# A decoder layer on eight cores: the order of the pieces on every engine is written anew

**Profiler page.** One profiled execution on the slowest core, in us unless ns is written; L12 is line 12 of the kernel. 1 busy time (PEld: TensorE's weight loads), 2 busy tenths in 40 slices (PEclk: granted clock), 3 DMA queues, 4 the chain that ended last, 5 costly groups with the idle time before them and its releaser, 6 DMA issues.

```text
span 448.8 us, 7413 instructions; the slowest of 8 cores (443.9 to 448.8 us)
## 1 busy us (share of the span) xinstructions
PE 415.3 (93%) x2448; PEld 225.5 (50%) x2448; DVE 325.3 (72%) x724; ACT 291.2 (65%) x630; POOL 218.3 (49%) x248
## 2 busy tenths in 40 slices
PE   3979999999999999999999868989999999999990
PEld 1344564554744744644645544433434566667640
DVE  1664776467757575378576989988899558998984
ACT  4468958647677575327555382468989988778741
POOL 9131442372134045034333433275585998678852
PEclk9997888888888888889999989999999999999997
DMA  7740670204451431301102014001400000000002
GB/s 187 213 117 6 184 198 3 82 25 101 155 150 37 140 89 29 96 1 48 48 0 55 11 43 90 3 23 50 130 1 3 0 1 1 1 1 0 4 1 93
DMA packets 15698, 27.20 MB, mean 61 GB/s; under 512 B 2856, under 2 KB 7336, under 8 KB 15532
## 3 DMA queue, kind: packets, MB, share of 16 engines
q1 hardware_dynamic: 15660, 26.72, 21.4%
HBM read 22.50 MB, written 1.05 MB: 52 GB/s over the span
## 4 chain that ended last, share of the span: by engine, by line
PE 75%; DVE 14%; DMA 3%; issue 3%; ACT 2%; POOL 2%; SPq 0%; POOLq 0%; DVEq 0%; ACTq 0%
PE bank L352 27%; PE bank L448 8%; PE bank L1420 8%; PE bank L412 6%; PE bank L1435 4%; PE bank L1084 4%; DVE c_mx L1248 3%; PE bank L363 3%; PE bank L396 3%; PE bank L1075 3%; PE bank L1057 2%; PE bank L1099 2%; PE bank L382 2%; DMA r_stage<-in_w_kv 2%; PE bank L432 2%
## 5 line engine op out<-in xcount | busy, mean ns | idle before, releaser
L352 PE MATMUL bank<-r_w,r_x_parts 128*128 128x512 f16 x504 | 133.1, 423 | 0.0
L352 PEld LDWEIGHTS bank<-r_w,r_x_parts 128*128 128x128 f16 x504 | 52.6, 106 | 66.8 <-issue 51.4
L448 PE MATMUL bank<-r_wo,r_out_t 128*128 128x512 f16 x192 | 52.3, 408 | 0.0
L1230 POOL TENSOR_TENSOR r_v<-r_scores,r_v 128x512 f16<-128x512 f32 x32 | 38.4, 1214 | 27.8 <-ACT r_scores L1166 27.4
L557 POOL TENSOR_TENSOR a_rno<-a_ssq,a_neg_half 128x8 f32<-128x8 f32 x16 | 27.1, 1691 | 43.9 <-DVE a_ssq L623 43.8
L1248 DVE TENSOR_REDUCE c_mx<-bank 128x1 f32<-128x512 f32 x64 | 41.3, 682 | 5.7 <-PE bank L1057 5.7
L576 POOL TENSOR_TENSOR a_ari<-a_ass,a_neg_half 128x4 f32<-128x4 f32 x16 | 17.9, 1122 | 48.6 <-DVE a_ass L653 48.6
L1166 ACT ACTIVATE r_scores<-bank 128x512 f32<-128x512 f32 x64 | 37.3, 601 | 3.4 <-PE bank L1075 3.4
L597 DVE SCALAR_TENSOR_TENSOR r_w<-r_stage,r_w 128x256 f16<-128x256 f32 x64 | 32.1, 551 | 7.8 <-ACT r_w L468 7.7
L412 PE MATMUL bank<-r_v,r_scores 128*128 128x128 f32 x256 | 36.7, 305 | 0.6 <-ACT r_scores L512 0.6
L412 PEld LDWEIGHTS bank<-r_v,r_scores 128*128 128x128 f32 x256 | 35.5, 219 | 2.6 <-issue 1.2
(11 more groups left out here) (176 smaller groups left out, 857.1 us busy)
## 6 DMA issues: line engine op xcount, KB each, us to landing
r_stage<-in_w_qg SPq DMA_DIRECT2D x16, 384.0 KB, 4.9
r_stage<-in_w_kv SPq DMA_DIRECT2D x16, 384.0 KB, 4.3
r_stage<-in_w_o SPq DMA_DIRECT2D x16, 256.0 KB, 3.2
r_stacks<-r_ctx SPq DMA_DIRECT2D x48, 32.0 KB, 2.2
r_wo<-in_down_scales SPq DMA_DIRECT2D x1, 1408.0 KB, 7.3
xs<-in_x SPq DMA_DIRECT2D x2, 512.0 KB, 6.1
r_ctx<-in_ctx SPq DMA_DIRECT2D x4, 256.0 KB, 3.6
out<-r_stage SPq DMA_DIRECT2D x4, 256.0 KB, 2.2
```

The lines of the kernel that those rows point to most:

```text
L352: ins = nc.tensor.matmul(pp[t][:], xT[a][:, kt, b * T + t * P:b * T + (t + 1) * P], w[k % 2][:, c, kt, kind * 512:(kind + 1) * 512], start ...
L448: ins = nc.tensor.matmul(y[t][:], oT[:, op, h, t * P:(t + 1) * P], wo[k % 2][:, wp, h, :], start=(begins and h == 0 and n == 0), stop=(END ...
L1230: nc.gpsimd.tensor_tensor(w_lo[:, n, :], wgt[:, h % 2, lt, :], w_hi[:, n, :], ALU.subtract).then_inc(s_wlo, 1)
```

**Starting point.**

- time, median of 3 runs: 451.06 us (450.31 to 452.49)
- the profiled execution: span of its slowest core: 448.8 us
- spans of the eight cores: 443.9 to 448.8 us
- TensorE busy: 415.3 us (93%), 2448 matmuls
- VectorE busy: 325.3 us (72%)
- ScalarE busy: 291.2 us (65%)
- GpSimd busy: 218.3 us (49%)
- mean granted TensorE clock, slowest core: 0.915
- moved by DMA: 27.20 MB

**Computes.**

```python
# x, ctx: (16, 256, 512)
x = layernorm(x + attn(x, Wqg, Wkv, Wo, ls_iaw, ls_hws))   # 16 heads, DK 64, DV 128
x = layernorm(x + xattn(x, ctx, ctx, gamma))               # 8 heads, over the channel axis
x = layernorm(x + ffn(x, gate_up_packed, gate_up_scales, down_packed, down_scales))

def attn(tokens, ...):
    qg = split_heads(tokens @ Wqg); kv = split_heads(tokens @ Wkv)
    q, gates = qg[..., :64], qg[..., 64:]
    k, v = kv[..., :64], kv[..., 64:]
    q, k, v = l2norm(q), l2norm(k), l2norm(v)
    attn = square(relu(1 - r * (1 - q @ k.T)))             # r = 1 / (exp(ls_iaw) + 1)
    out = tanh_norm(attn @ v) * tanh(silu(gates)) * exp(ls_hws)
    return out @ Wo

def xattn(q, k, v, gamma):      # (B, 256, 512) seen as 8 heads of 32 rows
    return gamma * (softmax(qh.T @ kh / sqrt(32)) applied to vh)

def ffn(x, ...):                # FP4 weights, one scale for 128 inputs, I = 1408
    gate, up = x @ dequant(gate_up)
    y = (silu(gate) * up) @ dequant(down).T
    return y / rms(y)
```

**Modification.** Every engine's list is another order of the same pieces. x of the second batch is loaded early and transposed between the slices of the first step (before: behind them). Sixteen waits are written between pieces of the lists, on counts of semaphores that other engines raise. The output projection now raises one semaphore for each tile of rows at its last head, in every step; the residual waits for its own tile alone, and the two readers of that semaphore that are new (the copy of the transposed output, the split of the output weights) wait for the projection that last read their target.

The diff, cut to its core; the lists of GpSimd and the middle of the others are left out.

```diff
--- before.py
+++ after.py
@@ -214,7 +214,7 @@
     s_o = sem("output_split")
     s_tro = sem("output_transposed")
     s_oT = sem("oT_ready")
-    s_y = sem("y_ready")
+    s_po = [sem(f"output_projected{t}") for t in range(TT)]
     s_z = sem("residual_added")
     s_st = sem("row_stats")
     s_mv = sem("row_moments")
@@ -232,6 +232,7 @@
     ENDS = [i == S - 1 or ORDER[i + 1][1] != ORDER[i][1] for i in range(S)]
     RESIDUALS = [sum(ENDS[:i]) for i in range(S + 1)]
     assert ENDS[S - 3] and ORDER[S - 3][1] == 0
+    LAST_OF = {k: max(i for i in range(S) if ORDER[i][0] == k) for k in range(NG)}
     LAST = {b: max(i for i in range(S) if ORDER[i][1] == b) for b in range(B)}
 
 
@@ -448,8 +449,8 @@
                 ins = nc.tensor.matmul(y[t][:], oT[:, op, h, t * P:(t + 1) * P], wo[k % 2][:, wp, h, :],
                                        start=(begins and h == 0 and n == 0),
                                        stop=(ENDS[u] and h == HG - 1 and n == 2))
-            if ENDS[u] and t == TT - 1 and h == HG - 1:
-                ins.then_inc(s_y, 1)
+            if h == HG - 1:
+                ins.then_inc(s_po[t], 1)
 
         return (broadcast_ls, transpose_scales, transpose_x, project, project_slice, transpose_qk, scores, aggregate,
                 transpose_o, project_out)
@@ -464,6 +465,10 @@
 
         def split(n):
             act.wait_ge(s_stage[n % STAGES], 16 * (n // STAGES + 1))
+            kind, i, _, _ = ALL_STAGES[n]
+            if kind == "wo" and i % HG == 0 and i >= 2 * HG:
+                for t in range(TT):
+                    act.wait_ge(s_po[t], LAST_OF[i // HG - 2] + 1)
             for src, dst in stage_pieces(*ALL_STAGES[n], n):
                 ins = nc.scalar.activation(dst[HI], src, ACT.Copy, scale=WS)
             ins.then_inc(s_whi, 1)
@@ -535,6 +540,7 @@
 
         def copy_oT(u, t):
             act.wait_ge(s_tro, TT * u + t + 1)
+            after(act, s_po[t], u)
             nc.scalar.activation(oT[:].rearrange("p a h t -> p (a h) t")[:, :, t * P:(t + 1) * P],
                                  tr16.rearrange("p (j t) -> p j t", t=P), ACT.Copy).then_inc(s_oT, 1)
 
@@ -611,6 +617,7 @@
 
         def copy_oT(u, t):
             dve.wait_ge(s_tro, TT * u + t + 1)
+            after(dve, s_po[t], u)
             nc.vector.tensor_copy(oT[:].rearrange("p a h t -> p (a h) t")[:, :, t * P:(t + 1) * P],
                                   tr16.rearrange("p (j t) -> p j t", t=P)).then_inc(s_oT, 1)
 
@@ -681,9 +688,9 @@
 
         def residual(u):
             b = ORDER[u][1]
-            dve.wait_ge(s_y, RESIDUALS[u] + 1)
             after(dve, s_z, TT * RESIDUALS[u])
             for t in range(TT):
+                dve.wait_ge(s_po[t], u + 1)
                 nc.vector.scalar_tensor_tensor(out=xs[:, b, t, :], in0=y[t][:], scalar=1.0 / (WS * WS),
                                                in1=xs[:, b, t, :], op0=ALU.mult, op1=ALU.add).then_inc(s_z, 1)
 
@@ -722,6 +729,8 @@
                 aggregate_norm, aggregate_scale, output, residual, row_variance, layernorm)
 
     phase = Phase(sync, tensor, scalar, gpsimd, vector)
+    phase.s_pp, phase.s_qkT, phase.s_sim, phase.s_ssq = s_pp, s_qkT, s_sim, s_ssq
+    phase.s_tro = s_tro
     phase.S, phase.TT, phase.z_all = S, TT, TT * RESIDUALS[S]
     phase.s_silu, phase.s_rel, phase.s_ags, phase.s_oT = s_silu, s_rel, s_ags, s_oT
     phase.s_z, phase.s_x1, phase.s_wlo, phase.stages = s_z, s_x1, s_wlo, len(ALL_STAGES)
@@ order of SyncE @@
-            self_load_x(0); self_load_weights(0); self_load_ls(); self_load_weights(1); self_load_weights(2)
-            self_load_weights(3); cross_load_gamma(); self_load_weights(4); self_load_weights(5)
-            self_load_scales(); self_load_weights(6); self_load_weights(7); self_load_x(1)
-            self_load_weights(8); self_load_weights(10); self_load_weights(11); self_load_weights(9)
-            self_load_weights(12); self_load_weights(13); self_load_weights(14); self_load_weights(15)
...
+            self_load_weights(0); self_load_scales(); self_load_weights(2); self_load_weights(1)
+            self_load_x(0); cross_load_gamma(); self_load_ls(); self_load_x(1); self_load_weights(3)
+            cross_load_ctx(0); cross_load_ctx(1); self_load_weights(4); self_load_weights(5)
+            self_load_weights(6); self_load_weights(7); cross_stack_ctx(0, 0); self_load_weights(8)
+            cross_stack_ctx(1, 0); self_load_weights(9); self_load_weights(10); cross_stack_ctx(1, 1)
+            self_load_weights(11); cross_stack_ctx(0, 1); self_load_weights(12); self_load_weights(13)
...
@@ order of TensorE, start @@
-            self_transpose_x(0, 0); self_broadcast_ls(); self_transpose_x(0, 1); self_project_slice(2, 0, 0)
-            self_project_slice(2, 1, 0); self_project_slice(0, 0, 0); self_project_slice(1, 1, 0)
-            self_project_slice(0, 1, 0); self_project_slice(1, 0, 0); self_project_slice(2, 0, 1)
-            self_project_slice(0, 1, 1); self_project_slice(1, 1, 1); self_project_slice(2, 1, 1)
-            self_project_slice(0, 0, 1); self_project_slice(1, 0, 1); self_project_slice(0, 1, 2)
-            self_project_slice(2, 0, 2); self_project_slice(2, 1, 2); self_project_slice(0, 0, 2)
-            self_project_slice(1, 0, 2); self_project_slice(1, 1, 2); self_project_slice(0, 0, 3)
-            self_project_slice(0, 1, 3); self_project_slice(1, 0, 3); cross_weigh(3, 8)
-            self_project_slice(1, 1, 3); self_project_slice(2, 0, 3); self_project_slice(2, 1, 3)
-            self_transpose_x(1, 0); self_transpose_scales(); self_transpose_x(1, 1)
-            self_transpose_qk(0, 0, False); self_transpose_qk(0, 1, False); self_project(1, 0, 0)
-            self_scores(0, 0); self_project(1, 0, 1); self_project(1, 1, 0); self_scores(0, 1)
-            self_aggregate(0, 0); self_project(1, 1, 1); self_project(1, 2, 0); self_aggregate(0, 1)
-            self_transpose_qk(1, 0, False); self_project(1, 2, 1); self_transpose_qk(1, 1, False)
-            self_project(2, 0, 0); self_scores(1, 0); cross_transpose_ctx(0); self_project(2, 0, 1)
-            self_scores(1, 1); self_project(2, 1, 0); self_transpose_o(0, 0, True, (cross.s_vlo, 1))
...
+            self_broadcast_ls(); self_transpose_x(0, 0); self_transpose_scales(); self_project_slice(1, 0, 0)
+            self_project_slice(0, 0, 0); self_transpose_x(0, 1); self_project_slice(2, 0, 0)
+            self_project_slice(2, 0, 1); self_project_slice(0, 0, 1); self_project_slice(1, 0, 1)
+            self_project_slice(2, 1, 0); self_transpose_x(1, 0); self_project_slice(0, 1, 0)
+            self_project_slice(0, 1, 1); self_project_slice(2, 1, 1); self_project_slice(1, 1, 0)
+            self_project_slice(2, 1, 2); self_transpose_x(1, 1); self_project_slice(1, 1, 1)
+            self_project_slice(0, 1, 2); self_project_slice(1, 1, 2); self_project_slice(0, 0, 2)
+            self_project_slice(2, 0, 2); self_project_slice(1, 0, 2); self_project_slice(0, 0, 3)
+            self_project_slice(0, 1, 3); self_project_slice(1, 0, 3); self_project_slice(1, 1, 3)
+            self_project_slice(2, 0, 3); self_project_slice(2, 1, 3); self_project(1, 0, 0)
+            self_transpose_qk(0, 0, False); self_project(1, 0, 1); self_transpose_qk(0, 1, False)
+            self_project(1, 1, 0); self_scores(0, 0); self_transpose_qk(1, 0, False); self_project(1, 1, 1)
+            self_scores(0, 1); self_aggregate(0, 0); self_transpose_qk(1, 1, False); self_project(1, 2, 0)
+            self_aggregate(0, 1); self_project(1, 2, 1)
+            pe.wait_ge(attention.s_qkT, 4); cross_transpose_ctx(0); self_scores(1, 0); self_project(2, 0, 0)
...
@@ order of TensorE, end @@
-            ffn_down(14, 0); ffn_group_sums(20, 2); ffn_group_sums(20, 3); ffn_down(14, 1); ffn_down(15, 0)
-            ffn_group_sums(21, 0); ffn_group_sums(21, 1); ffn_group_sums(21, 2); ffn_down(15, 1)
-            ffn_down(16, 0); cross_weigh(1, 0); ffn_group_sums(21, 3); ffn_down(16, 1); ffn_down(17, 0)
-            ffn_down(17, 1); ffn_down(18, 0); ffn_down(18, 1); ffn_down(19, 0); ffn_down(19, 1)
-            ffn_down(20, 0); ffn_down(20, 1); ffn_down(21, 0); ffn_down(21, 1)
...
+            ffn_down(10, 0); ffn_group_sums(19, 2); ffn_group_sums(19, 3); ffn_group_sums(20, 0)
+            ffn_group_sums(20, 1); ffn_down(10, 1); ffn_group_sums(20, 2); ffn_group_sums(20, 3)
+            ffn_group_sums(21, 0); ffn_group_sums(21, 1); ffn_down(11, 0); ffn_down(11, 1); ffn_down(12, 0)
+            ffn_down(12, 1); ffn_group_sums(21, 2); ffn_group_sums(21, 3); ffn_down(13, 0); ffn_down(13, 1)
+            ffn_down(14, 0); ffn_down(14, 1); ffn_down(15, 0); ffn_down(15, 1); ffn_down(16, 0)
+            ffn_down(16, 1); ffn_down(17, 0); ffn_down(17, 1); ffn_down(18, 0); ffn_down(18, 1)
+            ffn_down(19, 0); ffn_down(19, 1); ffn_down(20, 0); ffn_down(20, 1); ffn_down(21, 0)
+            ffn_down(21, 1)
 
...
@@ order of ScalarE, start @@
```

(109 more changed lines are left out.)

668 lines of the change are left out of this document (308 added, 360 removed).

**Forecast.** TensorE was taken to set the time almost everywhere, at a granted clock of 0.81, with only its holes to win. 451.1 - 3 (start) + 2 (middle) - 4 (end) = 446 us, range 437 to 456.

**Outcome.** The edit cost 0.83% of the run time.

| | before | after |
|---|---|---|
| time, median of the executions | 450.86 us (12) | 456.28 us (12) |
| ratio of the comparable executions | 1 | 1.0083, 95% interval 1.0058 to 1.0109 |
| profiled execution: span of the slowest core | 448.8 us | 454.6 us |
| spans of the eight cores | 443.9 to 448.8 us | 448.0 to 454.6 us |
| mean granted clock, by core | 0.906 to 0.918 | 0.965 to 0.978 |

The kernel became 0.8% slower, at a higher granted clock. The ratio is that of the fast executions, 11 before and 7 after. It compares two levels of the clock: in the profiled executions the cores of the kernel before hold 0.81 through most of attention, and those of the changed kernel 1.00.

A forecast was written before the change was run, and what follows sets the result against it.

The forecast's parts named there:

- Nothing is won from 41 to 200 us, and only TensorE's holes can be won: Dense middle: TensorE is busy 40.00 of 40 us (160 to 200); only holes of 3.6, 6.1 and 11 us can be won.
- the strongest way to slower: Five decodes and late x count in full, TensorE waits in the dense middle at 0.81 clock: 457 us; slower 0.27.
- The start, 3 us won: First slices and projections: ready about 6 us earlier through x transposed between slices, minus 3 for late x.
- The landing at 9.6 us: Start: a first landing of loads at 9.6 us before, expected to become perhaps 11 to 13.
- The middle, 2 us lost through five decodes in a row: 238 to 270 us, VectorE limits: five decodes ahead of the first cross maximum, net up to 7 us more, partly hidden.
- The end, 4 us won: After the last group sum: 16 down projections instead of 9 fill 5.8 us of the wait, of which 4 count.
- scaling also moves: End: the reason given for counting only 4 of the 5.8 us that seven more down projections would fill.

**Why the prediction was wrong.**

The forecast was 446 us, 5 us faster; measured was 0.83% slower (interval 0.58% to 1.09%).

**The main cause.** The new attention order makes TensorE wait 19.3 us between 34 and 253 us, where it waited 0.9 us before. On the runs compared, the kernel before ran that stretch at a mean clock of 0.85 and the changed one at 0.98, and the two cancel: the last projection ended at 253.8 us before and at 251.2 us after. At an equal clock they don't: on cores at a high clock (a mean above 0.945) the kernel before takes 422.9 us and the changed one 450.9, 28 us more, and with self-attention and cross-attention in the old order the last projection ended at 230.0 us on such cores, 21 us before that of the changed kernel. So the small measured loss is 28 us of a worse order less some 25 us of a higher clock, and that they came out so near to each other is luck. What is left in the measured difference is near the price of the feed-forward order: with that part alone put back, cores at a high clock took 447.9 us instead of 450.9.

**"Nothing is won from 41 to 200 us, and only TensorE's holes can be won": the step that failed.** I read a TensorE that is busy 40.00 of 40 us as a floor. It was a floor at a clock of 0.81 and for the old order, and I took both as given: the term for waits in the dense middle was nothing. The new order waits 19.3 us there. With self-attention alone put back in the old order, the last projection came at 231.1 us instead of 251.2, at a clock of 0.98 to 1.00 from 60 to 200 us in both, so the new order itself is 20 us slower there. That the faster clock alone makes such waits is ruled out: at it TensorE waited 1.2 to 3.5 us up to the last projection with the old order and 16.4 to 19.3 us with the new one. I named waits in the dense middle only as the strongest way to slower, at 457 us; the measured 456.3 is near it by luck, since I had them at a clock of 0.81, where cores of the changed kernel take 466.5 us. Which part of the order makes the waits stays open: x first again, the context stacks later, and splits mixed with other pieces moved the last projection by -1.7, +1.1 and +5.9 us. Whether it is the sixteen waits written into the lists was not tried by itself. That the waits are spread is shown: the longest is 2.8 us on the slowest core and 4.5 us on any.

**The start, 3 us won.** I had 6 us from the transposes of x between the slices, less 3 us for an x that comes late. The gap from the last slice to the first long projection, 7.2 us before, is gone, which is a little more than the 6. The slices ended 5.4 us later instead of 3, and not for the reason that I gave: with x first on the queue again they ended only 0.3 us earlier. TensorE's list now starts with a broadcast of the scales of attention, which waits for a load until 10.2 us, and the first slice starts at 14.7 us instead of 10.0. The landing at 9.6 us that I had reckoned with was that of a weight stage; x was there at 5.5 us. The long projections began at 34.0 us instead of 36.0 (medians); these 2.0 us were gone in the waits behind.

**The middle, 2 us lost through five decodes in a row.** From the last projection to the last output projection the kernel took 35.5 us before and 36.3 us after, and from there to the last cross scores 48.0 and 51.6 us: 4.4 us lost, twice the forecast. The five decodes took 6.9 us on VectorE (257.6 to 264.5 us on the slowest core), near the 7 us that I had given as the most. But little of the loss is waits behind them: from 234 to 345 us TensorE waited 2.8 us for the maxima on the slowest core, 1.7 before, and in all 10.5 us from the last projection to the last cross scores, 9.7 before (medians). What made the rest was not isolated. That such a row can cost much more was shown when eight decodes stood there: TensorE then waited 29.0 us for the maxima, 14.8 us in one piece. The Trainium skill (PSUM — Partial Sum Buffer, section Engine vs sequencer instructions) says that the queues of ScalarE, VectorE and GpSimdE are strict FIFO. By that rule the maxima can't pass the decodes, and the trace agrees: the first maximum starts at 258.1 us, right behind the last decode.

**The end, 4 us won: wrong in sign and in reading.** I took 19 us with 7.94 us of TensorE work as a hole of 11 us that more down projections could fill. There was no hole: of those 19 us, 10.4 lie behind the last matmul, in the residual, the norm and the store, and in the 8.4 us up to it TensorE was busy 7.94. Seven more down projections behind the last group sum only made that stretch longer, 11.7 us instead of 7.8. Nor could moving them back win it: with their old places the last group sum came 4.6 us later and cores at a high clock took 452.3 us. What the new order does win is behind the last down projection, 8.7 us instead of 10.5. What it loses is waits ahead of it: from the last weighted sum of cross-attention to the last down projection TensorE waits 4.8 us, and 0.8 us with the feed-forward part in the old order. That more scalings are left for the end (74 of VectorE's stand behind that weighted sum on one core, and 66 with the old order) fits this, and I had put it off with "scaling also moves"; no run moves the group sums alone.

**Clock, not forecast at all.** I had no term for it. It is 25 us between low and high cores of the same kernel before, as large as the whole loss at an equal clock.

**What to carry to other kernels.**

A TensorE that is full at a reduced clock is not at its floor, and an order that makes it wait can show no loss when its runs happen to have the higher clock; compare two orders on cores at the same clock, by the end of a named matmul. Before filling a hole at the end of a kernel, split the stretch at the last matmul: what lies behind it can't be filled with matmuls. Where VectorE is near full, count the pieces that an order leaves for its last stretch. A row of pieces that nobody needs yet should not stand in front of a piece that TensorE waits for.

**What the runs showed of the hardware.**

- The same program runs at two levels. In the traces a core holds either 1.00 or 0.81 through most of attention: in one execution core 1 reads 0.81 from 44 us to about 204 us and core 4 reads 1.00. The kernel before ends at 447.9 us on the one and 422.9 us on the other. Cores go in pairs (0 and 1, 2 and 3, and so on), not only by die. Some pairs had a still lower mean clock, 0.85 with 481 to 483 us in the changed kernel and down to 0.81 with 493 us in a variant of it; no trace shows where.
- The Trainium skill (TensorE: Matmul & The Clock Gate, Part 1, Seeing it yourself) describes a peak-current limiter that takes a whole die to 13/16 of the clock, 1.95 GHz, and calls it a third state beside the two of the clock gate. 13/16 is 0.8125, and the rows read 0.81, so the level agrees; that it takes the whole die doesn't, since in one execution cores 0 and 1 had a mean clock of 0.906 and 0.904 and cores 2 and 3 of the same die 0.970 and 0.968; core 2 reads 1.00 from 60 to 200 us.
- How often a core meets that level differs from one occasion to the next, and whether the order of the pieces changes it is not shown. In the runs compared, all eight cores of the profiled execution of the kernel before have it, and seven of twelve executions of the changed kernel have it on no core. In later runs, on three chips, the kernel before stayed free of it on every core in one of seven, six of seven and none of seven executions, 425.7 to 429.4 us where free. On the first of these chips 34 of its 56 cores were high, and 32 of 40 of the changed kernel with x first on the queue; on the second 52 of its 56, and 32 of 40 of the changed kernel with the context stacks later.
- Apart from that level, the clock fell to 0.50, which is 1.2 GHz, behind waits of TensorE. In the run with eight decodes in a row (core 0) it read 1.00 from 232 to 236 us and 0.71 from 236 to 240, with TensorE busy 4.2 of these 8 us, then 0.50 from 240 to 264 us; the 8 us without any matmul, 248 to 256, lie inside that stretch and not ahead of it. In the kernels that start attention in the old order it read 0.50 to 0.68 from 32 to 36 us on 31 of 32 cores, where TensorE had been busy 1.2 to 3.1 of the 4 us before, and 0.81 on the remaining one.
